# Audio tower on Trainium2: first frames in halves, a semaphore for the columns, rope first, and the k side of the first stacks on ScalarE's queue

## The chip, the cores and the metric

The kernel runs on the 8 cores of one Trainium2 chip (trn2), the same program on each, without talk between them. The time is that of the slowest core, in microseconds of the device. The kernel before took 959.56 us in the median of 3 runs (959.24 to 961.09).

## The reference

The input x holds 128 sequences of 125 frames with 40 features. A window of 5 frames is projected to 128 features, with a relu and a batch norm over all sequences. Then come two residual blocks, each on a layernorm of its input: latent attention, and a mixture of 8 experts, of which every token takes 2 by a gate.

```python
windows = jnp.concatenate([x[:, i:i + 121, :] for i in range(5)], axis=-1)
h = relu(einsum('btk,ok->bto', windows, W) + b)          # 128 x 121 x 128
out = (h - mean) * rsqrt(var + EPS) * gamma + beta       # statistics over all 128 sequences
# latent attention, 8 heads of 16, causal
cq, ckv = layernorm(x @ W_dq), layernorm(x @ W_dkv)
q = concat(cq @ W_uq, rope(cq @ W_qr))                   # 16 + 2 per head
k = concat(ckv @ W_uk, rope(x @ W_kr))
h = h + softmax(mask(q @ k.T * scale)) @ (ckv @ W_uv) @ W_o.T
# each expert: attention of 8 heads, layernorm, two gelu layers (128 to 512 to 128), layernorm
h = h + sum over e of gated[e] * expert_e(layernorm(h))
```

## The kernel before

**Work.** Each core normalizes and finishes 16 of the 128 sequences, in 4 groups (turns) of 4, but takes the statistics of the batch norm over all 128. So it first runs the convolution over 32 groups of 4 sequences (line 412): one group is two float32 products on TensorE, each recorded as two matmuls, hence 128 in all; ScalarE applies the relu (line 815), VectorE takes the statistics (line 1044), and four PSUM banks go round. The frames come in 16 transfers of two groups each into three slots (line 329), issued by SP; from the fourth on each waits for the conv of an earlier one, and one load of a constant follows each. ScalarE's queue loads conv_w and cols (line 807; cols holds the biases and scales, one per column), both on one semaphore, for which TensorE waits ahead of its first matmul and ScalarE ahead of its first relu (lines 411 and 808).

**Up to the first scores.** The order is written out by hand in the function `first` of each engine (TensorE line 589, ScalarE 907, VectorE 1175, POOL 1405, SP 370). Batch norm, transposition, layernorm, the products with `mla_cat`, two layernorms and a transposition give the latents (`a_latents`, line 889, signal `catT_out`). From them TensorE makes q (`a_q`), k (`a_k`), the rope projections (`a_rope`, line 558, eight matmuls) and v (`a_v`).

**Stacks.** Scores are taken in bfloat16 with operands split in three parts: top, mid and low. `top` (line 837, ScalarE, two activations) writes the projection as float32 into `left` and as bfloat16 into part 0; `rest` (line 295) subtracts; `mid` (line 851, ScalarE) rounds what is left to part 1; `low` (line 302) subtracts again to part 2. For q these two subtractions run on POOL, for k on VectorE. Six pairs of parts are summed by one product of 96 rows: `PAIRS` says which part of q and of k each pair has. So transfers from SBUF to SBUF copy part 0 three times, part 1 twice and part 2 once into `q_stack` and into `k_stack`, 12 transfers of 121 KB for each unit (`stack_up`, line 336). A unit is the latent attention (unit 0) or an expert (units 1 to 8 are experts 0 to 7). Unit 0 has 12 more of 15.1 KB for the rotated part (`stack_rotary`, line 352): `a_rotate` (line 1145, VectorE, three operations) makes `rotary`, whose rows 0 to 15 are q's and rows 32 to 47 k's; `r_tops` (line 857, ScalarE), `a_r_rest` (line 1156, VectorE), `r_mids` (line 863, ScalarE) and `r_lows` (line 1399, POOL) split it. All of these transfers are issued by SP, in the order unit 0, rotary, unit 1, unit 2. `score_max` (line 431) waits at its first block for all transfers of its unit.

**The turn.** After `first`, TensorE waits for the tops of unit 2 (lines 624 and 625) and goes on to the steps of turn 0, four blocks of each expert. `v_evac` (line 873, ScalarE) copies the values of expert 0 out of PSUM. In the later turns the latent attention of the next group is woven between the experts; the change does not touch those.

```python
            pe.wait_ge(conv_consts, 16 * len(CONV_CONSTS))
...
                        sp.wait_ge(ready[part].sem, ready[part].at(q, unit + 1))
                        sp.nop(nofuse=True)
                        for i, pair in enumerate(PAIRS):
                            if pair[side] == part:
                                sp.dma_start(stack[par][i:STACK:len(PAIRS), :],
                                             parts[par][part][:, :]).then_inc(arrived[par].sem, 16)
```

Of the kernel before, what the change touches and what calls it, by code (L numbers as in the profile page):

```python
# [47 lines left out]
ROPE = D // 8  # L48
# [41 lines left out]
def build_program(nc, args, x_dram, out):  # L90

    with ExitStack() as ctx:
# [81 lines left out]
        def signals(names, per_group=1):  # L174
# [1 line left out]
            return [Signal(n, per_group) for n in names.split()]  # L176


        (conv_consts, mla_consts, expert_consts, ffn_consts, zeroed, setup_dve,
         setup_pe, setup_rs, bias_done, half_done, half_sent) = (  # L180
            ctx.enter_context(nc.semaphore(n))
            for n in ("conv_consts", "mla_consts", "expert_consts", "ffn_consts", "zeroed", "setup_dve", "setup_pe",
                      "setup_rs", "bias_done", "half_done", "half_sent"))


        s_conv, s_relu, s_bnst = ([Signal(f"{n}{i}") for i in range(SETS)] for n in ("s_conv", "s_relu", "s_bnst"))
        s_x = [Signal(f"s_x{i}", 16) for i in range(X_SLOTS)]


        rotary_in = Signal("rotary_in", 2 * 16 * len(PAIRS))  # L190
# [65 lines left out]
        def parity(unit):  # L256

            return 0 if unit == 0 else (unit - 1) % 2
# [17 lines left out]
        def steps_before(unit):  # L276

            return {0: -G, 1: G, 2: 0}.get(unit, (unit - 1) * G)
# [37 lines left out]
        @block.sync  # L316
        def _(sp):
            def load_consts(names, sem):

                for name, _ in names:  # L320
                    sp.dma_start(const[name][:, :], args[name]).then_inc(sem, 16)

            for i in range(STAT_GROUPS // X_GROUPS):
                if i >= X_SLOTS:


                    last = (i - X_SLOTS + 1) * X_GROUPS - 1
                    sp.wait_ge(s_conv[last % SETS].sem, s_conv[last % SETS].at(last // SETS, 1))
                sp.dma_start(x_slot[i % X_SLOTS], x_dram[:, i * X_COLS:(i + 1) * X_COLS]).then_inc(s_x[i % X_SLOTS].sem, 16)
                if i >= X_SLOTS - 1:  # L330
                    load_consts(MLA_CONSTS[i - X_SLOTS + 1:i - X_SLOTS + 2], mla_consts)
            load_consts(MLA_CONSTS[i - X_SLOTS + 2:], mla_consts)
            load_consts(EXPERT_CONSTS, expert_consts)
            load_consts(FFN_CONSTS, ffn_consts)

            def stack_up(q, unit):

                par = parity(unit)
                sp.wait_ge(b_done.sem, b_done.at(q, steps_before(unit)))
                sp.nop(nofuse=True)  # L340
                sides = ((0, q_part, q_stack, (q_top, q_mid, q_low), q_in),
                         (1, k_part, k_stack, (k_top, k_mid, k_low), k_in))
                for part in range(3):
                    for side, parts, stack, ready, arrived in sides:
                        sp.wait_ge(ready[part].sem, ready[part].at(q, unit + 1))
                        sp.nop(nofuse=True)
                        for i, pair in enumerate(PAIRS):
# [4 lines that stand above are left out]
            def stack_rotary(n):  # L352

                sp.wait_ge(b_done.sem, b_done.at(n, -STEPS + G))
                sp.nop(nofuse=True)
                for part, ready in enumerate((r_top, r_mid, r_low)):
                    sp.wait_ge(ready.sem, ready.at(n, 1))
                    sp.nop(nofuse=True)
                    for side, stack in enumerate((q_stack[0], k_stack[0])):
                        for i, pair in enumerate(PAIRS):  # L360
                            if pair[side] == part:
                                sp.dma_start(stack[STACK + i:STACK_R:len(PAIRS), :],  # L362
                                             r_part[part][side * HP:side * HP + ROPE, :]).then_inc(rotary_in.sem, 16)

            def send(q, lo, hi, sem):

                sp.dma_start(out[q * G + lo:q * G + hi, :, :].rearrange("g t d -> t g d"),
                             acc[0:T, lo * D:hi * D].rearrange("p (g d) -> p g d", g=hi - lo)).then_inc(sem, 16)

            def first():  # L370

                stack_up(0, 0)
                stack_rotary(0)
                for unit in (1, 2):
                    stack_up(0, unit)

            def turn(q, ahead):

                for unit in range(3, UNITS):
                    stack_up(q, unit)  # L380
                if ahead:
                    stack_rotary(q + 1)
                    for unit in range(3):
                        stack_up(q + 1, unit)
                if ahead:
                    sp.wait_ge(acc_done.sem, acc_done.at(q, E))
                    send(q, 0, G, out_sent.sem)
                else:

                    sp.wait_ge(half_done, 1)  # L390
                    send(q, 0, G // 2, half_sent)
                    sp.wait_ge(acc_done.sem, acc_done.at(q, E))
                    send(q, G // 2, G, out_sent.sem)

            all_turns(sp, first, turn)
            sp.wait_ge(half_sent, 16)
            sp.wait_ge(out_sent.sem, out_sent.at(NQ - 1, 16))

        @block.tensor
        def _(pe):  # L400
# [7 lines left out]
                    shift += n  # L408
                return m

            pe.wait_ge(conv_consts, 16 * len(CONV_CONSTS))
            for g in range(STAT_GROUPS):
                i, p = divmod(g, SETS)
                slot = s_x[g // X_GROUPS % X_SLOTS]

                pe.wait_ge(slot.sem, slot.at(g // X_GROUPS // X_SLOTS, 16))
                pe.wait_ge(s_relu[p].sem, s_relu[p].at(i, 0))
                conv(g).then_inc(s_conv[p].sem, 1)

# [149 lines left out]
            def a_q(n, i):  # L569

                project(c_["mla_uq"], cqT, i, q_proj, k=QP)
# [17 lines left out]
            def first():  # L589
# [4 lines left out]
                a_cat(0, 1, 4)  # L594
                a_catT(0)
                pe.wait_ge(catT_out.sem, catT_out.at(0, 1))
                a_q(0, 5)
                a_k(0, 7)
                a_rope(0)
                pe.wait_ge(rotary_done.sem, rotary_done.at(0, 1))  # L600
                a_v(0)
                value_bias()
# [197 lines left out]
        def _(act):  # L800
# [2 lines left out]
                act.add_instruction(mybir.InstLoadActFuncSet(  # L803
                    act_func_set_id=EXP_LN_SET, name=nc.get_next_instruction_name(), engine=act.engine))

            for name, _ in CONV_CONSTS:
                act.dma_start(const[name][:, :], args[name]).then_inc(conv_consts, 16)
            act.wait_ge(conv_consts, 16 * len(CONV_CONSTS))
            for g in range(STAT_GROUPS):
                i, p = divmod(g, SETS)  # L810
                act.wait_ge(s_conv[p].sem, s_conv[p].at(i, 1))
# [90 lines left out]
            def a_xT_out(n, i):  # L902

                act.wait_ge(z1T_done.sem, z1T_done.at(n, 1))
                act.activation(xT[:, :], bank(i), ACT.Copy).then_inc(xT_done.sem, 1)

            def first():

                for p in range(SETS):
                    act.wait_ge(s_bnst[p].sem, s_bnst[p].at(STAT_GROUPS // SETS, 0))  # L910
                act.wait_ge(zeroed, 1)
                act.wait_ge(mla_consts, 16 * len(MLA_CONSTS))
                exp_log_table()
                a_h_tok(0)
                a_x0T(0)
                a_latents(0)
                top(0, 0, 0, 5)
                top(0, 0, 1, 7)
                mid(0, 0, 0)
                mid(0, 0, 1)  # L920
                r_tops(0)
                r_mids(0)
                a_v_out(0)
                for b in range(G):
                    exps(0, 0, b, b)
                    if b:
                        reciprocals(0, 0, b - 1, b - 1)
                reciprocals(0, 0, G - 1, G - 1)
                a_xT_out(0, 5)
                top(0, 1, 0, 6)  # L930
                top(0, 1, 1, 7)
                v_evac(0, 0, 5)
                mid(0, 1, 0)
                mid(0, 1, 1)
                top(0, 2, 0, 4)
                mid(0, 2, 0)
                top(0, 2, 1, 6)
                mid(0, 2, 1)
# [94 lines left out]
        def _(dve):  # L1033
# [141 lines left out]
            def first():  # L1175
# [5 lines left out]
                a_norm1(0, 1, 4)  # L1181
                a_norm1_out(0, 0, 6)
                a_norm1_out(0, 1, 4)
                rest(dve, 0, 0, 1)
                low(dve, 0, 0, 1)
                a_rotate(0)
                a_r_rest(0)

                dve.wait_ge(setup_pe, 1)
                for i in range(2):  # L1190
# [189 lines left out]
        def _(pool):  # L1380
# [24 lines left out]
            def first():  # L1405

                for k in range(3):
                    ahead_power(0, k)
                rest(pool, 0, 0, 0)
                low(pool, 0, 0, 0)  # L1410
                r_lows(0)
                ahead_power(0, 3)
                for unit in (1, 2):
                    rest(pool, 0, unit, 0)
                    low(pool, 0, unit, 0)
# [137 lines left out]
```

## Time and profile before

| | |
|---|---|
| Median of 3 runs | 959.56 us |
| The profiled execution, its own time | 966.19 us |
| Its span on the slowest core (core 2) | 964.4 us |
| Mean granted clock of TensorE, per core | 0.946 to 0.964 |
| First matmul on core 2 | 9.52 us |
| First scores of unit 0 | 110.64 us |
| First scores of unit 1 | 149.92 us |

Times within the span are counted from its start, on core 2, the slowest. Engines are PE (TensorE), PEld (its weight loads), DVE (VectorE), ACT (ScalarE), POOL (GpSimd) and SP; a q behind a name (SPq, ACTq) is that engine's issuing of transfers. L441 is line 441 of the kernel. Names in the rows leave out buffer numbers.

### The profile page before, as it was taken

To read this page: it belongs to the slowest core of one execution; us is meant where nothing else is said; L and a number is where in the kernel's file an instruction comes from. 1 tells how busy PE (TensorE), PEld (TensorE's weight loads), DVE (VectorE), ACT (ScalarE), POOL (GpSimd) and SP (SyncE) were. 2 spreads that over 40 slices of the span, in tenths; PEclk is the share of its full clock that TensorE was granted. 3 is DMA by queue.
4 is the path that set the end of the run, shared out by engine and by line. 5 is a ranking of instruction groups with operands and counts; after the bars stand their busy time and mean duration, and the time that the engine had idled before them with its cause. 6 is when DMAs were issued, how large, how long until landed. Compare 5 with 4: busy or idle time off the path is not lost.

```text
span 964.4 us, 25233 instructions; the slowest of 8 cores (950.1 to 964.4 us)
## 1 busy us (share of the span) xinstructions
PE 869.9 (90%) x9992; PEld 611.2 (63%) x9992; DVE 570.5 (59%) x1625; ACT 527.6 (55%) x958; POOL 290.7 (30%) x355
## 2 busy tenths in 40 slices
PE   6975667999999999999999998999999999897996
PEld 2432446778785558877865577878754677785443
DVE  2343324776754687776636778766456776564346
ACT  2432136667645566666555676666456666654432
POOL 0002013454510254453302444443113445431001
PEclk9985678999999999999999999999999999998887
DMA  5793104433220133433200333424002242420000
GB/s 120 181 284 131 39 25 107 120 93 97 73 63 1 29 96 84 116 86 104 72 2 13 86 93 86 111 66 114 21 0 63 73 116 75 120 69 1 1 0 11
DMA packets 70796, 73.36 MB, mean 76 GB/s; under 512 B 8199, under 2 KB 67607, under 8 KB 70423
## 3 DMA queue, kind: packets, MB, share of 16 engines
q1 hardware_dynamic: 70391, 71.61, 28.1%
q8 instruction: 80, 1.31, 0.6%
q14 instruction: 37, 0.30, 0.1%
q10 hardware_dynamic: 288, 0.14, 0.1%
HBM read 16.45 MB, written 0.99 MB: 18 GB/s over the span
## 4 chain that ended last, share of the span: by engine, by line
PE 70%; DVE 11%; SPq 8%; ACT 4%; issue 3%; DMA 2%; POOL 1%; POOLq 0%; DVEq 0%; ACTq 0%
PE psum L732 11%; PE psum L783 11%; PE psum L489 9%; PE psum L517 6%; PE psum L406 6%; PE psum L441 6%; SPq L349 5%; PE psum L458 5%; PE psum L468 5%; DVE z_tok L1082 4%; PE psum L498 3%; SPq L362 3%; DVE neg_max L1093 3%; PE psum L530 2%; PE psum L564 2%
## 5 line engine op out<-in xcount | busy, mean ns | idle before, releaser
L822 ACT ACTIVATE probs<-psum 121x484 f32<-121x484 f32 x288 | 151.7, 575 | 107.3 <-PE psum L468 106.6
L1093 DVE TENSOR_REDUCE neg_max<-psum 121x8 bf16<-121x968 f32 x144 | 167.4, 1162 | 52.6 <-PE psum L441 31.9
L1391 POOL TENSOR_TENSOR rstd<-veps,minus_half 121x4 f32<-121x4 f32 x64 | 64.7, 1011 | 306.7 <-DVE veps L1077 306.7
L1005 ACT ACTIVATE h1T<-psum,ecols 128x484 f32<-128x484 f32 x128 | 83.9, 664 | 96.5 <-PE psum L732 93.1
L783 PE MATMUL psum<-h1T,w 128*128 128x484 f32 x256 | 129.5, 594 | 0.0
L732 PE MATMUL psum<-x1T,w 128*128 128x484 f32 x256 | 129.3, 596 | 0.0
L441 PEld LDWEIGHTS psum<-k_stack,q_stack 96*121 96x121 bf16 (+1 forms) x1152 | 82.9, 139 | 58.0 <-issue 29.9
L441 PE MATMUL psum<-k_stack,q_stack 96*121 96x121 bf16 (+1 forms) x1152 | 92.6, 225 | 29.4 <-DVE neg_max L1093 14.3
L458 PE MATMUL psum<-q_stack,k_stack 96*121 96x121 bf16 (+1 forms) x1152 | 113.5, 222 | 0.0
L468 PE MATMUL psum<-ident_b,neg_max 121*121 121x121 bf16 x1152 | 112.7, 221 | 0.8 <-DVE neg_max L1093 0.8
L468 PEld LDWEIGHTS psum<-ident_b,neg_max 121*121 121x121 bf16 x1152 | 91.2, 137 | 3.5 <-DVE neg_max L1093 1.1
L458 PEld LDWEIGHTS psum<-q_stack,k_stack 96*121 96x121 bf16 (+1 forms) x1152 | 90.4, 138 | 3.5 <-issue 1.6
L489 PE MATMUL psum<-probs,v_one 121*32 121x121 f32 x2304 | 90.1, 274 | 0.5
L732 PEld LDWEIGHTS psum<-x1T,w 128*128 128x128 f32 x256 | 50.6, 199 | 57.8 <-issue 57.2
L489 PE MATMUL psum<-probs,ones 121*32 121x121 f32 x2304 | 86.3, 266 | 0.0
L299 POOL TENSOR_TENSOR q_left<-q_left,q_part 128x484 f32<-128x484 f32 x36 | 39.9, 1108 | 119.3 <-ACT q_part L848 119.3
L783 PEld LDWEIGHTS psum<-h1T,w 128*128 128x128 f32 x256 | 47.8, 198 | 43.3 <-issue 42.9
L1068 DVE BATCH_NORM_STATS2 st<-psum 121x6 f32<-121x128 f32 x128 | 28.5, 285 | 66.8 <-PE psum L512 66.8
L1082 DVE TENSOR_SCALAR z_tok<-s_tok,mv,rstd 121x128 f32<-121x128 f32 x128 | 67.0, 583 | 1.1 <-POOL rstd L1391 1.1
L1105 DVE TENSOR_TENSOR h1T<-psum,recip 128x242 f32<-128x242 f32 x64 | 26.2, 410 | 66.7 <-ACT recip L835 66.7
L406 PE MATMUL psum<-x1T,conv_w 80*128 80x484 f32 (+1 forms) x128 | 55.9, 599 | 9.5 <-DMA cols<-in_cols 9.5
L489 PEld LDWEIGHTS psum<-probs,ones 121*32 121x32 f32 x2304 | 63.8, 110 | 0.0
(141 smaller groups left out, 1338.2 us busy)
## 6 DMA issues: line engine op xcount, KB each, us to landing
q_stack<-q_part SPq DMA_DIRECT2D x216, 121.0 KB, 2.4
k_stack<-k_part SPq DMA_DIRECT2D x216, 121.0 KB, 2.4
x1T<-in_x SPq DMA_DIRECT2D x16, 468.8 KB, 4.7
w<-in_w SPq DMA_DIRECT2D x2, 2048.0 KB, 15.7
out<-acc SPq DMA_DIRECT2D x3, 242.0 KB
wo<-in_wo SPq DMA_DIRECT2D x1, 512.0 KB, 5.6
bo_rows<-in_bo_rows SPq DMA_DIRECT2D x1, 512.0 KB, 8.0
wq<-in_wq SPq DMA_DIRECT2D x1, 512.0 KB, 6.6
```

The costliest lines, as they stand in the source:

```text
L406: m = pe.matmul(bank(g % SETS), c_["conv_w"][0:n * D_IN, j * D:(j + 1) * D], x[0:n * D_IN, first_seq:first_seq + G, shift:shift + T], star ...
L441: m = pe.matmul(psum[0:T, h // HG, (h % HG) * T:(h % HG + 1) * T], head(q_stack[par], h, b, n), head(k_stack[par], h, b, n), start=h % HG ...
L458: pe.matmul(at[:, h * T:(h + 1) * T], head(k_stack[par], half * HG + h, b, n), head(q_stack[par], half * HG + h, b, n), start=h == 0, stop ...
L468: m = pe.matmul(at[:, h * T:(h + 1) * T], neg_max[b % 2][0:T, half * HG + h:half * HG + h + 1].to_broadcast([T, T]), ident_b[0:T, 0:T], st ...
L489: m = pe.matmul(psum[HP * j:HP * (j + 1), 7, col_at:col_at + T], of, probs[b % 2][0:T, h * T:(h + 1) * T], start=g == 0, stop=g == 1, skip ...
L732: pe.matmul(bank(c), const["w1"][:, e * F + c * D:e * F + (c + 1) * D], x1T[:, e * C:(e + 1) * C], start=True, stop=True).then_inc(up_done ...
L783: m = pe.matmul(bank(4 + e % 2), const["w2"][:, e * F + c * D:e * F + (c + 1) * D], h1T[:, c * C:(c + 1) * C], start=c == 0, stop=c == FC - 1)
L822: act.activation(probs[b % 2][0:T, half * C:(half + 1) * C], psum[0:T, 2 + half, 0:C], ACT.Exp, scale=MLA_SCALE if unit == 0 else EXP_SCAL ...
L1005: act.activation(h1T[:, c * C:(c + 1) * C], bank(c), ACT.Gelu, bias=ecol(f"bf1_{c}", e)).then_inc(gelu1_done.sem, 1)
L1082: ins = dve.tensor_scalar(dst, src, t_mv[0:T, 2 * i:2 * i + 1], t_rstd[0:T, i:i + 1], ALU.subtract, ALU.mult)
L1093: dve.tensor_reduce(neg_max[b % 2][0:T, :].rearrange("p (a h) -> p a h", a=2), psum[0:T, 0:2, 0:C].rearrange("p a (h k) -> p a h k", h=HG) ...
L1391: pool.tensor_tensor(dst[0:T, 0:m], src[0:T, 0:m], minus_half[0:T, 0:m], ALU.pow).then_inc(rstd_sig.sem, 1)
```

## The change

Five edits, all for the time up to the first expert:

- The first transfer of frames becomes two halves, one group of four sequences each, with a semaphore each; TensorE waits for one half ahead of each of its first two groups.
- cols gets a semaphore of its own. TensorE waits for conv_w only, ScalarE for cols.
- TensorE runs the rope projections ahead of q and k; VectorE rotates ahead of rest and low of k; ScalarE makes r_top and r_mid ahead of and between the tops; POOL takes r_low ahead of low of q; SP issues the rotary transfers ahead of unit 0's.
- For turn 0, the k side of the transfers of units 0 and 1, and of the rotary ones, 18 in all, is issued by ScalarE between its activations.
- ScalarE's v_evac of expert 0 moves behind the mids and k transfers of unit 1.

```diff
-            for i in range(STAT_GROUPS // X_GROUPS):
+            half = X_COLS // X_GROUPS
+            for i in range(X_GROUPS):
+                sp.dma_start(x_slot[0][:, i * half:(i + 1) * half],
+                             x_dram[:, i * half:(i + 1) * half]).then_inc(first_x[i], 16)
+            for i in range(1, STAT_GROUPS // X_GROUPS):
...
                     for side, parts, stack, ready, arrived in sides:
+                        if side and q == 0 and unit < 2:
+                            continue
...
-                    for side, stack in enumerate((q_stack[0], k_stack[0])):
+                    for side, stack in enumerate((q_stack[0], k_stack[0])[:1 if n == 0 else 2]):
...
+                stack_rotary(0)
                 stack_up(0, 0)
-                stack_rotary(0)
...
-            pe.wait_ge(conv_consts, 16 * len(CONV_CONSTS))
+            pe.wait_ge(conv_weights, 16)
...
-                pe.wait_ge(slot.sem, slot.at(g // X_GROUPS // X_SLOTS, 16))
+                if g < X_GROUPS:
+                    pe.wait_ge(first_x[g], 16)
+                else:
+                    pe.wait_ge(slot.sem, slot.at(g // X_GROUPS // X_SLOTS, 16 if g // X_GROUPS % X_SLOTS else 0))
...
                 pe.wait_ge(catT_out.sem, catT_out.at(0, 1))
+                a_rope(0)
                 a_q(0, 5)
                 a_k(0, 7)
-                a_rope(0)
...
-            act.wait_ge(conv_consts, 16 * len(CONV_CONSTS))
+            for (name, _), loaded in zip(CONV_CONSTS, (conv_weights, conv_cols)):
+                act.dma_start(const[name][:, :], args[name]).then_inc(loaded, 16)
+            act.wait_ge(conv_cols, 16)
...
+            def stack_k(unit, part):
+
+                ready, par = (k_top, k_mid, k_low)[part], parity(unit)
+                act.wait_ge(ready.sem, ready.at(0, unit + 1))
+                act.wait_ge(b_done.sem, b_done.at(0, steps_before(unit)))
+                for i, pair in enumerate(PAIRS):
+                    if pair[1] == part:
+                        act.dma_start(k_stack[par][i:STACK:len(PAIRS), :],
+                                      k_part[par][part][:, :]).then_inc(k_in[par].sem, 16)
+
+            def stack_rotary_k(part):
+
+                ready = (r_top, r_mid, r_low)[part]
+                act.wait_ge(ready.sem, ready.at(0, 1))
+                for i, pair in enumerate(PAIRS):
+                    if pair[1] == part:
+                        act.dma_start(k_stack[0][STACK + i:STACK_R:len(PAIRS), :],
+                                      r_part[part][HP:HP + ROPE, :]).then_inc(rotary_in.sem, 16)
...
                 a_latents(0)
+                r_tops(0)
                 top(0, 0, 0, 5)
+                r_mids(0)
+                stack_rotary_k(0)
                 top(0, 0, 1, 7)
+                stack_rotary_k(1)
                 mid(0, 0, 0)
+                stack_k(0, 0)
                 mid(0, 0, 1)
-                r_tops(0)
-                r_mids(0)
+                stack_rotary_k(2)
+                stack_k(0, 1)
+                stack_k(0, 2)
                 a_v_out(0)
...
                 top(0, 1, 1, 7)
-                v_evac(0, 0, 5)
+                stack_k(1, 0)
                 mid(0, 1, 0)
                 mid(0, 1, 1)
+                stack_k(1, 1)
+                stack_k(1, 2)
+                v_evac(0, 0, 5)
...
+                a_rotate(0)
+                a_r_rest(0)
                 rest(dve, 0, 0, 1)
                 low(dve, 0, 0, 1)
-                a_rotate(0)
-                a_r_rest(0)
...
+                r_lows(0)
                 low(pool, 0, 0, 0)
-                r_lows(0)
```

## Rows read from the trace of the kernel before

**Rows 1.** The page's first line.

```profile
span 964.4 us, 25233 instructions; the slowest of 8 cores (950.1 to 964.4 us)
```

**Rows 2.** The chain of waits of core 2: start us, us, what.

```profile
1.18 8.30 DMA cols<-in_cols
9.52 55.88 PE psum L406 x128
...
87.79 3.89 PE psum L517 x4
91.68 6.63 PE psum L564 x8
...
100.97 0.69 SPq L362
...
108.39 2.00 DMA k_stack<-r_part
...
110.64 1.05 PE psum L441 x8
...
140.31 0.61 SPq L349
...
149.92 1.07 PE psum L441 x8
...
152.33 1.05 PE psum L441 x8
```

**Rows 3.** Windows of core 2: stretch; busy of PE, PEld, DVE, ACT, POOL; PEclk, DMA, GB/s.

```profile
93.00:98.00 5.00, 5.00 (x7) 0.71 (x5) 1.45 (x2) 1.04 (x2) 1.10 (x1) 0.50 0.72 188
103.00:108.00 5.00, 1.71 (x9) 1.41 (x7) 1.29 (x2) 0.00 (x0) 0.38 (x1) 0.81 0.09 24
...
108.70:118.00 9.30, 6.01 (x39) 4.59 (x40) 2.33 (x2) 0.57 (x1) 0.00 (x0) 0.50 0.02 5
119.00:130.00 11.00, 9.63 (x198) 8.14 (x197) 3.15 (x4) 5.00 (x10) 0.00 (x0) 1.00 0.01 2
```

**Rows 4.** First DMA issues (0.5 to 2.0), KB each, median us to landing.

```profile
x1T<-in_x SPq DMA_DIRECT2D x1, 468.8 KB, 6.5
conv_w<-in_conv_w ACTq DMA_DIRECT2D x1, 128.0 KB, 5.5
...
x1T<-in_x SPq DMA_DIRECT2D x2, 468.8 KB, 8.5
```

**Rows 5.** Windows of core 2 at the head, columns as in rows 3.

```profile
2.00:3.00 1.00, 0.00 (x0) 0.00 (x0) 0.90 (x3) 0.00 (x0) 0.00 (x0) 1.00 0.84 166
3.00:4.00 1.00, 0.00 (x0) 0.00 (x0) 0.10 (x5) 0.00 (x0) 0.00 (x0) 1.00 0.86 264
4.00:5.00 1.00, 0.00 (x0) 0.00 (x0) 0.00 (x0) 0.00 (x0) 0.00 (x0) 1.00 1.01 201
5.00:6.00 1.00, 0.00 (x0) 0.00 (x0) 0.00 (x0) 0.00 (x0) 0.00 (x0) 1.00 1.18 206
```

**Rows 6.** The timeline of core 2, 0 to 17: start us, us, engine, line.

```profile
0.74 0.41 ACTq L807 DMA_DIRECT2D conv_w<-in_conv_w  x1
0.74 1.31 SPq L329 DMA_DIRECT2D x1T<-in_x  x3
...
1.18 0.45 ACTq L807 DMA_DIRECT2D cols<-in_cols  x1
...
13.20 1.28 ACT L815 ACT_TABLE_LOAD   x1 [13.20 <-PE psum L406]
...
16.34 0.33 SPq L329 DMA_DIRECT2D x1T<-in_x  x1
...
16.70 0.40 SPq L321 DMA_DIRECT2D recip<-in_causal  x1
```

**Rows 7.** The timeline of core 2, ScalarE, the k tops of units 1 and 2.

```profile
141.16 0.66 ACT L848 ACTIVATE k_part<-psum,ecols 128x484 bf16<-128x484 f32 x1
...
148.16 0.66 ACT L848 ACTIVATE k_part<-psum,ecols 128x484 bf16<-128x484 f32 x1
```

More of the change, by code:

```diff
@@ L176, in signals @@
             return [Signal(n, per_group) for n in names.split()]
-        (conv_consts, mla_consts, expert_consts, ffn_consts, zeroed, setup_dve,
+        (conv_weights, conv_cols, mla_consts, expert_consts, ffn_consts, zeroed, setup_dve,
          setup_pe, setup_rs, bias_done, half_done, half_sent) = (
             ctx.enter_context(nc.semaphore(n))
-            for n in ("conv_consts", "mla_consts", "expert_consts", "ffn_consts", "zeroed", "setup_dve", "setup_pe",
+            for n in ("conv_weights", "conv_cols", "mla_consts", "expert_consts", "ffn_consts", "zeroed", "setup_dve", "setup_pe",
                       "setup_rs", "bias_done", "half_done", "half_sent"))
@@ L187, in build_program @@
         s_x = [Signal(f"s_x{i}", 16) for i in range(X_SLOTS)]
+        first_x = [ctx.enter_context(nc.semaphore(f"first_x{i}")) for i in range(X_GROUPS)]
         rotary_in = Signal("rotary_in", 2 * 16 * len(PAIRS))
@@ L804, in exp_log_table @@
                     act_func_set_id=EXP_LN_SET, name=nc.get_next_instruction_name(), engine=act.engine))
-            for name, _ in CONV_CONSTS:
-                act.dma_start(const[name][:, :], args[name]).then_inc(conv_consts, 16)
-            act.wait_ge(conv_consts, 16 * len(CONV_CONSTS))
+            for (name, _), loaded in zip(CONV_CONSTS, (conv_weights, conv_cols)):
+                act.dma_start(const[name][:, :], args[name]).then_inc(loaded, 16)
+            act.wait_ge(conv_cols, 16)
             for g in range(STAT_GROUPS):
```

## The prediction

> **What bounds the kernel now.** The page's first line gives the cores as 950 to 964 us [rows 1]: none has a trouble of its own, and the slowest stands for all. The change touches only the first 160 us, and what time is worth there is read from the chain of waits [rows 2]. Four places in it matter. The first matmul starts at 9.52, released by the landing of cols. From there 128 matmuls run for 55.88 us without a hole, and the norms follow. At 87.79 the latents are there; 3.89 us of q and k projections and 6.63 us of rope projections precede the rotation. Then SP's queue issues the twelve rotary transfers, from 100.97 on; the last is under way from 108.39 for 2.00 us, and the first scores start at 110.64. It is like that again for expert 0: SP's issues stand in the chain from 140.31, scores start at 149.92. From the second scores of expert 0 (152.33) on the chain is nearly all TensorE, so what is gained ahead of that arrives at the end, unless the clock takes some of it.
>
> The clock comes from the windows [rows 3]: 0.50 (1.2 GHz) in 93 to 98, and again in 108.7 to 118, after a stretch in which TensorE was busy for 1.71 of 5 us; 1.00 (2.4 GHz) after 119. The costs below are at these levels.
>
> **1. The head.** The first matmul waits for conv_w, cols and 468.8 KB of frames. Issued at 0.74, conv_w took 5.5 us and the frames 6.5 [rows 4]; cols, from 1.18, took 8.3 [rows 2]. So they were there at 6.2, 7.2 and 9.5. Afterwards TensorE waits for conv_w and half of the frames, 0.13 + 0.24 = 0.37 MB. By 4.0 the windows [rows 5] had moved 0.17 + 0.26 = 0.43 MB, so 0.37 by 3.8. The whole frames and conv_w, 0.61 MB, were moved by 4.9 and landed 1.3 (conv_w) and 2.3 (frames) later. So the start lies between 5.1 and 6.1, and at 7.2 if the half lands no sooner than the whole did. I take 5.7: **3.8 us earlier** (2.3 to 4.4). ScalarE needs cols at the end of the first group, 3.7 us after the start (its table load at 13.20, [rows 6]), now 9.4. Cols was in at 9.5 beside whole frames, and is in sooner beside halves. The second transfer is needed after two groups of 3.3 us, at 12.3; it and the third took 8.5 us in the mean [rows 4] and are there by 9.5 to 11. SP's added issue, at most 0.46 us, pushes these by as much, under a cover of 2 us. Loads of constants hang on the conv's signals and move along.
>
> **2. Rope first.** Eight rope matmuls pass ahead of four, so the rotation starts at 87.79 + 6.63 = 94.4. From the end of rope to the first rotary issue it was 100.97 - 98.31 = 2.7 us (three VectorE operations and r_top), so that issue comes at **97.1**. What is passed: on VectorE rest and low of k, which now wait longer for k_top anyway; on POOL low of q, behind one subtraction of 1.10 (POOL's only one in 93 to 98, [rows 3]), while its q_mid comes later still; on ScalarE the tops, behind r_top and r_mid. q_top comes at about 98.3, k_top at 100.3 to 101.9. The value projection and the bias matmuls move from behind the rotation to behind q_top, 2 us sooner, and are off the path. The bias sum on VectorE (two operations, 1.29, [rows 3]) now stands behind low of k, some 2 us before TensorE asks for it; without that cover it costs its 1.29.
>
> **3. Two queues.** The twelve q and k transfers went out beneath the rope matmuls (DMA share 0.72 in 93 to 98, [rows 3]); only the twelve rotary ones were exposed. Now all 24 come after 97.1, twelve on each queue. No row shows ScalarE issuing such a transfer. The nearest: side by side, loads took 0.41 and 0.45 on ACT, and three took 1.31 (0.44 each) on SP, which alone takes 0.33 for these and 0.40 for constants [rows 6]. So a neighbour costs 0.0 to 0.11 us. SP's stack transfers were (108.39 - 100.97) / 11 = 0.67 apart; together with ScalarE's I take 0.68, on ScalarE 0.6 to 0.8. Eleven of them from 97.1, with 0.3 us of waits for parts, put the last start at 104.9 and its landing, 2.4 later, at **107.3**: the bound by issue. If ScalarE issues nothing while an activation runs, part of its seven activations in between (0.6 each) comes on top: 110.3.
>
> The other bound is that of the DMA engines. At one transfer per 0.65 us the 121 KB ones kept them busy at 0.72, which is 0.47 us of each engine per transfer. The 15 KB ones at the same pace made 0.09 [rows 3], which is 1.4 of 16 engines: either thin over all, or 0.47 us of two engines each. In the second case these two have 24 x 0.47 = 11.3 us of work from 97.1 on, and with the other 1.5 us of a landing of 2.0 the end is at **109.9**; with packets overlapping as in the window whose share is 1.18 [rows 5] it is 108.2. In the first case issue decides. I take 108.6 where the landing was at 110.4: **1.8 us** (3.1 to 0.1, and -3.4 with the rival B).
>
> The Trainium skill bears on it (DMA: Bandwidth & Descriptors, "Why a DMA increments its semaphore by 16 and not by 1"): the number of engines is the largest up to 16 that divides the slowest dimension on both sides; for a rotary write onto 2 partitions that is the second case. By it at its worst the sum is 1.3 us smaller than mine; the share of 0.09 agrees.
>
> **4. Expert 0.** From q_top on: three q issues of SP from 140.3 to 142.2; k_top at 141.8 [rows 7]; three k issues on ACT to 143.8; both mids, which now stand behind them, at 144.3 and 144.8; k's mid and low issues 144.9 to 146.8, landing near 148.6 for 149.9. But what stood behind is late now: v_evac, for which nobody waits before the turn, and the tops of expert 1. Its k_top comes after v_evac (0.6), two activations (1.2), POOL's rest (1.1), a mid (0.6) and two activations (1.2), at 146.8 + 4.7 = 151.5 to 151.8; it was at 148.8 [rows 7]. TensorE waits for it before the second scores, at 152.33. So 1.3 us shrink to **0.5** (1.4 to -0.4).
>
> **Sum:** 3.8 + 1.8 + 0.5 = 6.1 us. The profiled execution took 966.19 us around its span of 964.4, so 960.1 by it. It lies 6.6 us above the median of 959.56; a saving in a stage that all cores go through alike is the same in either, so 959.56 - 6.1 = **953.5**.
>
> **The rivals.**
> A. *The DMA engines, or the late ScalarE, eat both stack gains.* For it: one queue alone makes 0.72. The head stays, and at most 0.8 of the rest: 955.0 to 955.8. Chance 0.20.
> B. *Issues of the two queues exclude each other.* Then 24 at 0.63 end at 111.8, landing at 113.8: 3.4 us lost for 110.4; expert 0 loses 0.4; with 3.8 from the head 959.6, no change. Against it: five issues at the head, 3 x 0.33 + 2 x 0.40 = 1.8 us at their prices alone, went in 1.31 us [rows 6]. Chance 0.08. The Trainium skill (Perfetto Trace Analysis, "DMA Instruction — HWDGE (DVE, Sync)") states such a rule, that the descriptor generator is shared and locked by one issuer at a time; those five agree with it for a part of each issue at most.
> C. *ScalarE's issues are dear*, the one that ends slower. At a pace d the landing is at 97.1 + 0.3 + 11d + 2.4 = 99.8 + 11d, and expert 1's k_top slips by 6(d - 0.61). The gain is 3.8 + (110.4 - 99.8 - 11d) + (4.5 - 6d) = 18.9 - 17d. It turns at d = 1.11 and is a loss of 0.2% at 1.22; at 1.3 the time is 962.8. For it: no row has such an issue; against: ACT and SP took the same for loads. Chance 0.05.
> D. *The head doesn't do what it says*: the half lands with the whole, 2.3 for 3.8: 955.0. Chance 0.04.
> E. *More comes*: start at 5.1, landing at 107.3, expert 0 at its 1.4: 4.4 + 3.1 + 1.4 = 8.9, so 950.7. Chance 0.11.
>
> **How the numbers follow.** Forecast 0.52 (its own range 951.5 to 955). The range 949.8 to 958.0 takes in A, D and E with 1 to 2 us for the clock's phases, and leaves out B, C and some tails. Some 0.2% (1.9 us) is what a measurement of this kernel can tell from no change. Forecast, A, D and E make 0.87, less 0.02 for a clock that rises later: faster 0.85, same 0.10 (B and that), slower 0.05 (C).
>
> **What would show it.** Right: the first matmul at 5.1 to 6.1 and a conv of near 55.9 us; the first rotary issue 9.3 us after the latents, for 13.2; ACT issues of 0.6 to 0.8; first scores 21 us after the latents, for 22.9; second scores of expert 0 released by tops on ScalarE. Wrong: issues above 0.9 on either queue (B, C), landings above 4 us (A), conv matmuls that wait for frames or relus (D), or a longer stretch at 1.2 GHz.

## The result, and the profile after

| | before | changed | changed to before |
|---|---|---|---|
| median, us | 959.42 (8 runs) | 955.81 (8 runs) | ratio 0.9959, 95% interval 0.9946 to 0.9971 |

By the ratio that is 2.8 to 5.2 us less, where the prediction said 6.1. One run of the changed kernel, at 1053.65, was disturbed and is not in the ratio, though it is in the median; without it the median is 955.40. The profiled execution took 955.4 us.

Because the time is that of the slowest of eight cores, and which core that is changes from run to run, I read the gain by stages, each as the mean over the eight cores of one profiled execution. "Latents" is the end of their second activation, which is also the 87.74 just ahead of the 87.79 in [rows 2]; "xT" is the start of the activation that hands expert 0 its input.

| mean of 8 cores, us | before | changed | gain | predicted |
|---|---|---|---|---|
| first matmul | 9.25 | 4.99 | 4.3 | 3.8 |
| first matmul to the aggregation of the batch norm | 57.72 | 57.76 | 0.0 | 0 |
| latents to first rotary issue | 13.10 | 9.38 | 3.7 | 3.9 |
| latents to first scores | 22.79 | 22.29 | 0.5 | 1.8 |
| first scores to xT | 25.51 | 25.76 | -0.25 | 0 |
| xT to first scores of expert 0 | 13.51 | 13.14 | 0.4 | 0.5 |
| second scores of expert 0, from the start | 151.88 | 147.02 | 4.9 | 6.1 |

By the second scores, then, 4.9 us are there, inside the interval of the whole time. The 0.25 us lost between the first scores and xT go with the granted clock: after the first scores it stayed at 0.50 (1.2 GHz) for 8.0 us in the mean of the cores, for 7.5 before. What is behind the second scores took 800 us on cores with a mean clock of 0.963 to 0.964 and 812 us on one at 0.947 in the kernel before, and 798 to 800 us at 0.963 to 0.965 in the changed one, so no part of the rest needs the change to explain it. (The prediction called the chain behind the second scores nearly all TensorE; on the page of the kernel before TensorE has 70% of the whole chain, VectorE 11% and SP's issues 8%.)

The changed kernel's first line and its chain of waits, on core 1, now the slowest, answer to [rows 1, 2]:

```profile
span 953.5 us, 25234 instructions; the slowest of 8 cores (944.4 to 953.5 us)
```

```profile
0.74 4.35 DMA conv_w<-in_conv_w
5.09 0.04 issue
5.13 15.77 PE psum L413 x32
20.92 7.32 DMA x1T<-in_x
28.24 0.04 issue
28.29 19.91 PE psum L413 x48
...
83.97 0.75 ACT yT L903
84.71 0.14 issue
84.85 6.78 PE psum L574 x8
...
94.11 0.64 ACT q_left L854
94.75 0.55 ACT q_part L858
95.30 0.49 ACTq L933
...
102.98 4.16 DMA k_stack<-k_part
107.14 0.09 issue
107.23 1.06 PE psum L451 x8
```

The head is there: the wait is now for conv_w, and cols no longer stands in the chain. Rope stands first behind the latents. But the stretch from there to the scores is ruled by ScalarE's queue and ends in a landing of 4.16 us. The last one of [rows 2], a small rotary transfer, took 2.00, and the 121 KB ones of the kernel before took 2.4 in the median of its page. The windows of the same core (columns as in rows 3) show why:

```profile
94.00:98.00 4.00, 2.56 (x12) 2.59 (x13) 0.65 (x1) 2.34 (x5) 2.15 (x2) 0.67 0.07 21
98.00:100.00 2.00, 2.00 (x11) 2.00 (x11) 0.66 (x1) 1.28 (x3) 0.49 (x1) 0.50 0.17 51
100.00:106.00 6.00, 0.89 (x5) 0.60 (x3) 1.86 (x3) 1.21 (x2) 0.61 (x1) 0.50 1.10 244
105.00:106.00 1.00, 0.00 (x0) 0.00 (x0) 0.00 (x0) 0.00 (x0) 0.00 (x0) 0.50 1.06 215
106.00:106.50 0.50, 0.00 (x0) 0.00 (x0) 0.00 (x0) 0.00 (x0) 0.00 (x0) 0.50 0.29 50
106.50:107.00 0.50, 0.00 (x0) 0.00 (x0) 0.00 (x0) 0.00 (x0) 0.00 (x0) 0.50 0.00 0
```

For six microseconds, 100 to 106, the DMA engines are busy at a share of 1.10 and move 244 GB/s (the share adds up the times of packets, and where these overlap it passes 1). That is 1.46 MB, about the twelve q and k transfers of 121 KB, and the scores start when it is over. The share holds at 1.06 up to 106 and is gone half a microsecond later, so the sixteen engines end within about half a microsecond of each other. In the kernel before they moved 188 GB/s at 0.72 [rows 3], beneath the rope matmuls.

### The profile page after: what moved, and what is told of

It reads as the page before. It is cut to its first block, busy times and chain, and to the rows that moved or that the text cites. A ratio compares the mean times of both kernels' runs of the same rounds, so it can differ in the third digit from the quotient of the medians.

```text
span 953.5 us, 25234 instructions; the slowest of 8 cores (944.4 to 953.5 us)
## 1 busy us (share of the span) xinstructions
PE 860.2 (90%) x9992; PEld 607.9 (64%) x9992; DVE 569.8 (60%) x1625; ACT 527.5 (55%) x958; POOL 290.3 (30%) x355
## 4 chain that ended last, share of the span: by engine, by line
PE 68%; DVE 11%; SPq 7%; ACT 5%; DMA 4%; issue 3%; ACTq 1%; POOL 1%; POOLq 0%; DVEq 0%
PE psum L742 11%; PE psum L793 10%; PE psum L499 9%; PE psum L527 6%; PE psum L451 6%; SPq L356 5%; PE psum L468 5%; PE psum L478 5%; PE psum L413 4%; DVE z_tok L1120 4%; PE psum L508 3%; DVE neg_max L1131 3%; PE psum L540 2%; SPq L369 2%; PE psum L574 2%
## 5 line engine op out<-in xcount | busy, mean ns | idle before, releaser
L742 PE MATMUL psum<-x1T,w 128*128 128x484 f32 x256 | 125.3, 580 | 0.0
L793 PE MATMUL psum<-h1T,w 128*128 128x484 f32 x256 | 123.6, 569 | 0.0
L1106 DVE BATCH_NORM_STATS2 st<-psum 121x6 f32<-121x128 f32 x128 | 28.5, 285 | 57.1 <-PE psum L522 57.1
```

What stands on the lines that cost most here:

```text
L742: pe.matmul(bank(c), const["w1"][:, e * F + c * D:e * F + (c + 1) * D], x1T[:, e * C:(e + 1) * C], start=True, stop=True).then_inc(up_done ...
L793: m = pe.matmul(bank(4 + e % 2), const["w2"][:, e * F + c * D:e * F + (c + 1) * D], h1T[:, c * C:(c + 1) * C], start=c == 0, stop=c == FC - 1)
```

## The experiments

The kernels of one group ran on one chip: e1 to e4, e5 to e8, and the four of the last group. On all three of these chips the kernel before itself scattered by 2% and more from run to run, so the ratios of whole times decide little, and each verdict is taken from the stages. Where a kernel was profiled twice, the first matmul, "latents to scores" and "xT to scores" repeat to 0.2 us; the conv repeats only to 0.5 us, and the second scores, which add up everything ahead of them, to 1.3 us. All stages in this section are means over eight cores of one profiled execution. The kernel before was profiled once; its row and the first one of the changed kernel are from the section above and from another chip.

**e1_head and e2_stacks: the change in two halves.** e1 is the kernel before with the first two points of the change, e2 the changed kernel without them:

```diff
-            pe.wait_ge(conv_consts, 16 * len(CONV_CONSTS))
+            pe.wait_ge(conv_weights, 16)
...
-            for i in range(STAT_GROUPS // X_GROUPS):
+            for i in range(X_GROUPS):
+                sp.dma_start(x_slot[0][:, i * half:(i + 1) * half],
...
```

> The kernel before with the head edits alone (half frames, two semaphores). Theory H, that the head is nearly the whole gain: first matmul near 5.0 on all cores, 955.5 to 956.5 us, first scores still 22.8 us after the latents. Theory S, that frames running short take the head's gain back and the stacks bring what is left: 957.5 to 959 us, with waits for frames of 2 us and more in the conv of the slowest cores.

> The changed kernel with the head edits undone, so rope first, two queues and the later v_evac alone. Theory H: 958.5 to 959.5 us, first scores 22.3 us after the latents. Theory S: 957 us or less. The share of the DMA engines passes 1.0 while the q and k transfers of unit 0 run, in either.

| us | first matmul | conv | latents to scores | xT to scores | second scores | ratio of the whole time |
|---|---|---|---|---|---|---|
| before | 9.25 | 57.72 | 22.79 | 13.51 | 151.88 | 1 |
| e1_head | 4.83 | 57.50 | 22.98 | 13.46 | 147.79 | 0.9949 (0.9899 to 0.9998) |
| e2_stacks | 9.17 | 57.49 | 22.19 | 13.17 | 150.74 | 1.0015 (0.9952 to 1.0078) |
| changed | 4.99 | 57.76 | 22.29 | 13.14 | 147.02 | 0.9959 |

Theory H holds by the stages; the ratio of e1 can't tell it from theory S. The head brings 4.1 to 4.4 us, and the stacks about 1 (0.5 and 0.35 us in their two stages).

Whether the earlier start runs into the frames is less clear than the means of the conv say. Waits for frames add up to 4.0 us over all eight cores before, 3.4 in e1 and 3.5 in the changed kernel. But 3.0 of the 4.0 are on one core, whose conv took 61.8 us where the other seven took 57.1 in the mean (such a core, 62.6, stands in one of the thirteen other profiles, r_rope_last). In the changed kernel four cores wait, 0.2 to 1.5 us each, and in its second execution six, 6.2 us together. If the one slow conv is an accident of that execution, some 0.6 us of the head's gain are given back in the conv. With one profile of the kernel before this stays open.

**e6_whole_frames: halves or the semaphore.**

```diff
-            for i in range(X_GROUPS):
-                sp.dma_start(x_slot[0][:, i * half:(i + 1) * half],
-                             x_dram[:, i * half:(i + 1) * half]).then_inc(first_x[i], 16)
-            for i in range(1, STAT_GROUPS // X_GROUPS):
+            for i in range(STAT_GROUPS // X_GROUPS):
```

> The changed kernel with the first transfer of frames whole again, the semaphore of cols kept. The half is worth what the whole lands later: first matmul at 7.2, for 5.0, if halves are what let TensorE start; at 5.0 to 5.5 if the semaphore of cols alone is the gain. Stages behind the conv as in the changed kernel.

The first matmul came at 6.47 in the mean, 5.78 to 7.74 over the cores. So the semaphore of cols gives 2.8 us and the halves 1.5 more: neither of the two pure cases. In both kernels it is conv_w that TensorE waits for last, on all eight cores: it took 5.0 to 6.9 us beside whole frames (5.7 in the mean) and 3.8 to 4.7 beside halves (4.2). Core 1 of the changed kernel, with KB and us to landing; its cols took 5.2 for the 8.3 of [rows 2], and landed just behind the second half:

```profile
x1T<-in_x SPq DMA_DIRECT2D x1, 234.4 KB, 4.1
conv_w<-in_conv_w ACTq DMA_DIRECT2D x1, 128.0 KB, 4.3
...
cols<-in_cols ACTq DMA_DIRECT2D x1, 4.5 KB, 5.2
```

**e4_one_queue: what the second queue is worth.** Rope stays first; the `continue` of `stack_up` and all calls of `stack_k` and `stack_rotary_k` are gone.

```diff
-                        if side and q == 0 and unit < 2:
-                            continue
...
-                    for side, stack in enumerate((q_stack[0], k_stack[0])[:1 if n == 0 else 2]):
+                    for side, stack in enumerate((q_stack[0], k_stack[0])):
...
-                stack_rotary_k(0)
...
-                stack_k(1, 0)
```

> The changed kernel with every transfer issued by SP again, rope first kept. If issue is what a second queue saves: the last of 24 issues starts 15 us after the first, first scores 26.5 to 27.5 us after the latents, and 960 to 961 us. If the DMA engines are the bound whatever issues, 22.5 to 23.5 us and 956 us.

First scores came 27.35 us after the latents: issue does bound one queue. The ratio of the whole time, 1.0021 (0.9978 to 1.0064), fits second scores at 152.79 for 151.88. The last of 24 issues starts at 108.69 on core 2, 15.4 us after the first, and lands in the usual time:

```profile
108.69 2.42 DMA k_stack<-k_part
```

So rope first by itself loses 4.5 us (27.35 for 22.8), and the second queue wins 5.0 back: the edit's 0.5 is the difference of two large terms. One queue starts an issue every 0.66 us, and two, side by side, one each every 0.64 to 0.70. Without the first on each queue, one issue lasts 0.59 us in the mean on one queue and 0.62 to 0.63 on each of two. Queues that exclude each other would have doubled the pace, so rival B is out; a neighbour costs 0.02 to 0.04 us.

**e5_half_bytes: bytes or something else.** In unit 0 of turn 0 the q and k transfers carry half of the columns, with as many issues as before, so the scores there lack half of the tokens. POOL also zeroes the two stacks at the start, which SP and ScalarE wait for. The cut shows k's side; q's is alike.

```diff
-                        act.dma_start(k_stack[par][i:STACK:len(PAIRS), :],
-                                      k_part[par][part][:, :]).then_inc(k_in[par].sem, 16)
+                            dst = dst.rearrange("p (h c) -> p h c", h=H)[:, :, 0:C // 2]
+                            src = k_part[par][part][:, 0:C // 2]
+                        act.dma_start(dst, src).then_inc(k_in[par].sem, 16)
```

> The changed kernel, in which the 12 q and k transfers of unit 0 in turn 0 carry only the first half of the columns (the other half of these two stacks stays zero, so the scores of unit 0 in turn 0 lack half of the tokens). Theory D, that bytes saturate the DMA engines: with half of them the last landing falls from 4.1 to 2.5 us or less, and the first scores come 20.5 to 21 us after the latents, for 22.3. Theory T, that two engines with the rotary transfers are the tail, or that landings are long for another reason than bytes: 22 us and more.

20.15 us from the latents to the scores, for 22.29. The last landing is back at 2 us (rows of core 1: the chain, then the issues by line):

```profile
99.67 1.94 DMA k_stack<-k_part
```

```profile
q_stack<-q_part SPq DMA_DIRECT2D x6, 60.5 KB, 2.1
k_stack<-k_part ACTq DMA_DIRECT2D x6, 60.5 KB, 2.1
```

The windows at that place (97 to 100) show a share of 0.72 at 174 GB/s. Theory D holds: bytes. On core 1 the last issue starts 8.7 us after the first rotary one in both kernels, and only the landing differs.

The total alone doesn't rule out the case in which two engines are the tail, as these too would have less to do: 12 x 0.47 + 12 x 0.24 = 8.5 us for 11.3. Two other things do. All twelve q and k transfers of this run land in 1.9 to 2.2 us, also those right behind eleven rotary ones, where two overfilled engines would have held them up. And in the changed kernel the share of all sixteen stays at 1.06 until half a microsecond before the end; two engines alone would show as a share near 0.13.

**e3_rope_last: the order of unit 0 put back, two queues kept.**

```diff
+                stack_up(0, 0)
                 stack_rotary(0)
-                stack_up(0, 0)
...
-                a_rope(0)
                 a_q(0, 5)
                 a_k(0, 7)
+                a_rope(0)
...
+                top(0, 0, 0, 5)
+                top(0, 0, 1, 7)
+                mid(0, 0, 0)
+                mid(0, 0, 1)
+                stack_k(0, 0)
+                stack_k(0, 1)
+                stack_k(0, 2)
                 r_tops(0)
-                top(0, 0, 0, 5)
                 r_mids(0)
                 stack_rotary_k(0)
-                top(0, 0, 1, 7)
                 stack_rotary_k(1)
-                mid(0, 0, 0)
-                stack_k(0, 0)
-                mid(0, 0, 1)
                 stack_rotary_k(2)
-                stack_k(0, 1)
-                stack_k(0, 2)
```

> The changed kernel with the order of unit 0 put back (rope last, q and k transfers ahead of the rotary ones), two queues kept. Theory R, that rope first gave away the cover which the rope matmuls were for 12 big transfers: these are hidden again, only 6 rotary issues per queue are exposed, first scores 19 to 20.5 us after the latents, 953 to 954 us. Theory Q, that the DMA engines bound the 24 transfers in any order: 22.3 us after the latents, 955.8 us.

> e3_rope_last again. By the stages (first scores 2.3 us sooner after the latents) its ratio should lie 0.0024 below that of the changed kernel; if what a stage gains ahead of the first expert is lost later, the same ratio.

First scores come 19.99 us after the latents, and 20.16 when run again: theory R, 2.3 and 2.2 us sooner than in the changed kernel. Second scores came at 144.05 and 145.32; in the second execution the conv and the way from the first scores to xT are 0.5 us longer each. The twelve big transfers run beneath the rope matmuls again, and six rotary issues on each queue are exposed. The timeline of core 1 (start us, us, engine, line):

```profile
85.26 4.23 SPq L356 DMA_DIRECT2D q_stack<-q_part  x6
...
87.89 3.89 ACTq L924 DMA_DIRECT2D k_stack<-k_part  x6
...
94.54 0.61 ACT L871 ACTIVATE r_part<-rotary 64x484 bf16<-64x484 f32 x1 [6.11 <-DVE rotary L1192]
...
95.23 4.14 SPq L369 DMA_DIRECT2D q_stack<-r_part  x6
95.87 0.61 ACT L876 ACTIVATE r_part<-rotary_left 64x484 bf16<-64x484 f32 x1 [0.72 <-DVE rotary_left L1198]
95.88 4.35 ACTq L933 DMA_DIRECT2D k_stack<-r_part  x6
```

One thing more stands in it. r_top was ready at 95.2 for both queues, but ScalarE's issue starts at 95.88, in the moment when the activation ahead of it in the program, r_mid, has its own wait met. Here, and in the changed kernel's first issue, an issue on ScalarE stands behind the wait of the activation ahead of it, and not behind its execution.

**e7_fewer_rotary and e8_frames_first: on from there.** e7 has three edits on e3. The padding of the rope projection becomes a second copy of its 16 rows, the pairs are put in an order in which two neighbours can be written by one transfer, and q's mid of expert 0 goes ahead of k's transfers. e8 loads wo and bo_rows behind the frames.

```diff
-        return [np.pad(w[:, i], ((0, 0), (0, HP - ROPE))) for i in (by_dim_r, by_dim_r ^ 1)]
+        return [np.concatenate([w[:, i]] * 2, 1) for i in (by_dim_r, by_dim_r ^ 1)]
...
+            for at, n in RUNS[side][part]:
+                eng.dma_start((q_stack, k_stack)[side][0][STACK + DR * at:STACK + DR * (at + n), :],
+                              r_part[part][side * HP:side * HP + n * ROPE, :]).then_inc(rotary_in.sem, 16)
...
+                mid(0, 1, 0)
                 stack_k(1, 0)
-                mid(0, 1, 0)
                 mid(0, 1, 1)
...
 EXPERT_CONSTS = (
+    ("wo", E * D), ("bo_rows", E * D),
```

> Rope last and two queues (as in e3_rope_last), with every rotary row made twice by the projection, so that 4 rotary transfers per side do the work of 6, and with q's mid of expert 0 ahead of k's top transfers. If issue bounds the exposed part, the first scores come 18.6 to 19.2 us after the latents, for 20.0; if landing does, 20. Expert 0: 12.6 to 12.9 us from xT to scores, for 13.15, if the late mid counts; 13.1 if the engines' bytes do. About 952.5 us where the kernel before has 959.5.

> e7_fewer_rotary with wo and bo_rows (1 MB) loaded behind the last frames and waited for ahead of the bias matmuls. If constants among the frames are what makes the conv wait on some cores, no core waits for frames after the first group and the conv's end spreads over less than 1 us beside the clock's part: another 0.5 to 1 us, near 951.8. If frames come late for HBM's sake alone, no change.

| us | conv | waits for frames, 8 cores | latents to scores | xT to scores | second scores | ratio to before |
|---|---|---|---|---|---|---|
| e3_rope_last | 57.54 | 4.0 | 19.99 | 13.17 | 144.05 | 0.9961 (0.9917 to 1.0004) |
| e7_fewer_rotary | 57.68 | 4.2 | 19.70 | 12.51 | 143.03 | 0.9863 (0.9811 to 0.9916) |
| e8_frames_first | 57.14 | 1.3 | 19.54 | 12.57 | 142.69 | 0.9898 (0.9856 to 0.9940) |

The fewer rotary transfers gave 0.3 us, not 1. The last issue starts 1.1 us sooner after the latents (16.5 for 17.6), but the end of the rotary transfers comes 2.7 to 3.1 us behind it over the cores, for 2.1 to 2.2. Two of each side's four carry twice as much and two as much as before, and the last two of ScalarE's queue are one of each kind; which of them ends last, the trace doesn't say, as they share a semaphore.

The mid ahead of the k transfers gave 0.65 us in expert 0, which is all that this one line moves. In expert 0 the last landing is k's on all eight cores. Its issue starts 11.1 us after xT before, 9.8 in the changed kernel and 9.45 in e7; it lands in 2.3, 3.2 and 3.0 us. So the changed kernel won 1.3 us by issue there, and lost 0.9 of them to longer landings. Rows of core 1, first the changed kernel, whose mid (L865) stands behind k's issues; the rows behind it are the last q transfer, in which the chain sees the end, and the last k transfer, which is issued at 143.08 and lands some 0.1 us ahead of the scores:

```profile
133.27 0.57 ACT L915 ACTIVATE xT<-psum 128x484 f32<-128x484 f32 x1 [7.34 <-PE psum L514]
...
138.78 1.83 ACTq L924 DMA_DIRECT2D k_stack<-k_part  x3
...
140.66 0.61 ACT L865 ACTIVATE q_part<-q_left 128x484 bf16<-128x484 f32 x1 [1.91 <-issue]
```

```profile
142.61 3.56 DMA q_stack<-q_part
```

```profile
k_stack<-k_part ACTq DMA_DIRECT2D x1, 121.0 KB, 3.3
```

Then e7_fewer_rotary, in which it comes 5.4 us after xT for 7.4:

```profile
125.86 0.57 ACT L919 ACTIVATE xT<-psum 128x484 f32<-128x484 f32 x1 [7.35 <-PE psum L518]
...
131.23 0.60 ACT L869 ACTIVATE q_part<-q_left 128x484 bf16<-128x484 f32 x1
131.37 1.90 ACTq L928 DMA_DIRECT2D k_stack<-k_part  x3
...
140.65 1.05 PE L455 MATMUL psum<-k_stack,q_stack 96*121 96x121 bf16 x8 [1.58 <-ACT k_part L862]
```

Its last row is the second scores of core 1, and there they do wait for the tops of expert 1, the gate that the prediction had put into the changed kernel; in the mean of the cores they still come 2.4 us behind the first ones. e8 has the shortest conv of all runs in both of its executions, 57.14 and 56.82 us, for 57.68 and 57.72 of e7. But e5, in which the constants stay among the frames, had 57.16 on the same chip, so the first difference is within the scatter of the conv, and the 0.5 to 0.9 us are likely rather than shown.

**The versions side by side.** The changed kernel, e3, e7 and e8 again, on one chip:

> The changed kernel itself, unaltered, beside the versions below on one chip. Ratio to the kernel before of 0.995 to 0.997; stages as in its first profile.

> e7_fewer_rotary again. By the stages 3.3 us below the changed kernel (0.3 us in unit 0 and 0.6 in expert 0 beyond e3_rope_last, at like clocks): ratio 0.0034 below it; its turns also issue 4 rotary transfers fewer each, which stands off the path.

> e8_frames_first again: the same as e7_fewer_rotary or up to 0.0006 lower.

| us | conv | latents to scores | xT to scores | second scores | ratio to before |
|---|---|---|---|---|---|
| r_after | 57.89 | 22.36 | 13.14 | 147.04 | 0.9892 (0.9820 to 0.9965) |
| r_rope_last | 58.05 | 20.16 | 13.23 | 145.32 | 0.9862 (0.9748 to 0.9976) |
| r_fewer_rotary | 57.72 | 19.68 | 12.52 | 143.28 | 0.9875 (0.9818 to 0.9933) |
| r_frames_first | 56.82 | 19.57 | 12.56 | 141.98 | 0.9871 (0.9732 to 1.0010) |

The stages repeat but for the conv, and with it the second scores: those of e7 come 3.8 to 4.0 us ahead of those of the changed kernel, and those of e8 4.3 to 5.1 us. On this chip all intervals of whole times overlap, the changed kernel's among them. So e7 beats the kernel before by whole times, on two chips; that it and e8 beat the changed kernel is shown up to the first expert, and not at the end. The changed kernel itself came out at 0.9892 where 0.995 to 0.997 was expected, with an interval that reaches into it. The expectations that put differences into ratios (0.0024, 0.0034 and 0.0006) were beyond what this chip could tell. The waits for frames over eight cores went from 4.2 us in e7 to 1.3 in e8, and from 3.0 to 0.0 in the second executions.

## Why the prediction came out as it did

- **Direction and range** held: 955.8 in 949.8 to 958.0. The size did not: 3.6 us by the medians for 6.1, at the edge of rival A, which stood at 955.0 to 955.8 with a chance of 0.20, and by the first of the two causes that A names. The sign that the prediction had given for it, landings above 4 us, is there.
- **1, the head.** 4.3 us for 3.8, within its own range. The sum had the halves landing last; on all cores it was conv_w, which landed 1.5 us sooner beside halves than beside whole frames (e6). Splitting it, 2.8 of the 4.3 are the semaphore's. The mean of the conv is unchanged, but see e1: the kernel before owes 0.6 us of its mean to one core, so that the covers held is not quite shown.
- **2, rope first.** The first rotary issue came 9.4 us after the latents, predicted 9.3. Everything passed was covered as said.
- **3, two queues**: the term that was mis-sized, 1.8 us for a measured 0.5. But for ScalarE's first (1.1 to 1.2 us), the issues cost what was said (0.64 to 0.70), and the seven activations didn't hold them up. Two things were off. ScalarE's first issue on core 1 starts at 94.93 and SP's at 94.28: it stands behind the wait of r_mid, which is met when rotary_left is there, at 94.9 (rows below), and 0.65 us of the second queue's lead are gone; on core 1 the last issue starts 18.3 us after the latents for 17.1. And the landing was 4.2 for 2.4. The prediction had the row for it, 0.72 for one queue, and used it for two engines that the rotary transfers might fill. That bound of 109.9 was near the measured place (110.0, put on the time base of before) by luck, for a reason that e5 and the windows exclude. What the sum left out: twelve transfers that follow each other at twice the pace ask for 1.4 of the DMA engines. At 0.5 us each they take 6 us from wherever the first one starts, and rope first had moved that start behind six rotary issues.

```profile
94.23 0.65 DVE L1198 TENSOR_TENSOR rotary_left<-rotary,r_part 64x484 f32<-64x484 f32 x1 [0.67 <-ACT r_part L871]
94.28 4.20 SPq L369 DMA_DIRECT2D q_stack<-r_part  x6
94.93 1.10 ACTq L933 DMA_DIRECT2D k_stack<-r_part  x1
```

- The rule of the Trainium skill that was weighed there (DMA: Bandwidth & Descriptors, "Why a DMA increments its semaphore by 16 and not by 1") is in keeping with the rotary share, 0.12 to 0.14 with two queues for 0.09 with one, and landings of 2.1 us; but two busy engines decided nothing here. The same page's section "Issuing engines are not separate DMA queues" says that a second issuer saves issue time alone and adds no engines: by this trace that is the whole case, 5.0 us saved in issue (e4), and behind it the pace of the engines, 244 GB/s for the twelve transfers.
- **4, expert 0.** 0.4 for 0.5, the number by luck. The 1.3 us of issue came as said (11.1 to 9.8 us after xT). The step that failed is the gate behind them: the tops of expert 1 were as late as said (15.1 us after xT on core 1, predicted 15.2 to 15.5), but the second scores still came 2.4 us behind the first, ruled by the maximum. What shrank the 1.3 us was the landing of the first ones, 3.2 us for 2.3. That this is bytes again, as in unit 0, is likely and was not tested there.
- **Rivals.** B is out by e4 and the pace of both queues; C by the ACT issues of 0.64 to 0.70; D by first matmuls at 4.6 to 5.5. E's extra for the head came nearly whole (4.3 of 4.4), its stacks didn't. A is what happened in unit 0, where e5 shows the DMA engines as the cause; in expert 0 a longer landing ate 0.9 of 1.3 us.
- **Open.** Whether the last 1 us between 4.9 at the second scores and 3.6 in the medians is scatter, comes from the one slow conv in the only profile of the kernel before, or is given back later isn't settled: the interval, 2.8 to 5.2, holds all of them.

## What to carry to other kernels

Before work is moved ahead to start a chain sooner, ask what that work was covering: here the rope matmuls hid twelve transfers, and with rope first these became the tail, which cost 4.5 us with one queue and left the second queue to pay them back. Two queues double the pace of issue and not that of the engines: multiply the DMA share of one queue by two, and where it passes 1, cost the transfers by their bytes over the rate reached (here 244 to 261 GB/s) and not by issues. And a semaphore shared by a large and a tiny transfer makes the reader wait for the slower of the two: 2.8 us here for 4.5 KB that TensorE never reads.

## What the runs showed of the hardware

- Copies from SBUF to SBUF in rows of 968 bytes ran at 188 GB/s with one queue issuing (share 0.72) and reached 244 GB/s and a share of 1.10 with two (the changed kernel, 100 to 106 us of core 1), 261 GB/s and 1.09 in e3 (89 to 93 us of core 1); landings grew from 2.4 to 4.2 us.
- Two queues issuing side by side started a transfer every 0.64 to 0.70 us each, one queue alone every 0.66 us (e4).
- ScalarE's issue of a transfer waits until the activation ahead of it has its wait met (95.88 and 94.93 us, in the same tenth as that activation's release), and an activation behind three issues waits for all of them (1.9 us, the row with "<-issue").
- A 128 KB load issued beside a 234 KB transfer landed after 3.8 to 4.7 us over the cores, beside one of 469 KB after 5.0 to 6.9 (e6).
